# One transformer block on one core: an order of its own for the end of the work, and one copy moved

## The diff under test

Two things in the list, and one in who does what.

The end is written out by hand. From the last pv on: evac, round 3, oT, round 4, yT, round 5, proj, norm2, rounds 6 and 7, h2, round 8, h2_split, route, pick 0 to 3, up_end 0 to 4, down 8, gated, turn_end 0 to 2, turn, down_end. Each round is headed by its gate where that is not yet in the list. Against before: proj and norm2 stand ahead of round 6, gates 6 to 8 behind norm2, h2 ahead of round 8, pick ahead of up_end 0, turn behind the last turn_end. (The planner's loops that made the end are gone; up to round 2 and for all other work the list is the same but for k_set.)

Gates 1 to 5 of chunk LAST go to GpSimd, at 384 columns; gates 6, 7 and 8 stay on VectorE (`vector_gates`).

k_set of chunk 1 becomes ripe 18.0 after k and not 5.2: it stands between maximum 78 and maximum 79, not between 52 and 53.

```diff
-        elif kind == "h2":
-            plan.extend([("h2_split", a), ("route", a)])
-            for f in range(1, FC + 1):
...
-            plan.extend([("up_end", 0), *(("pick", a, i) for i in range(4)), *(("up_end", i) for i in range(1, EP))])
-            plan.extend([("down", LAST, FC), ("gated", LAST), ("turn_end", 0), ("turn", LAST)])
-            plan.extend([*(("turn_end", i) for i in range(1, ET)), ("down_end",)])
...
-            side.append((now + 5.2, ("k_set", a)))
+            side.append((now + (18.0 if a == CHUNKS[2] else 5.2), ("k_set", a)))
...
+    left = [f for f in range(1, FC + 1) if ("vin", LAST, f) not in plan]
+
+    def rounds(n):
+        for f in left[:n]:
+            if ("gate", LAST, f) not in plan:
+                plan.append(("gate", LAST, f))
+            plan.extend([("vin", LAST, f), ("down", LAST, f - 1)])
+        del left[:n]
+
+    u = order[-1]
+    rounds(1)
+    plan += [("oT", u)]
+    rounds(1)
+    plan += [("yT", u)]
+    rounds(1)
+    plan += [("proj", u), ("norm2", END)]
+    rounds(2)
+    plan += [("h2", END)]
+    rounds(1)
+    plan += [("h2_split", END), ("route", END)]
+    rounds(len(left))
+    plan += [*(("pick", END, i) for i in range(4)), *(("up_end", i) for i in range(EP))]
+    plan += [("down", LAST, FC), ("gated", LAST), *(("turn_end", i) for i in range(ET)), ("turn", LAST), ("down_end",)]
...
+    vector_gates = [("gate", LAST, f) for f in range(FC // 2 + 2, FC + 1)]
+    gate_no = {x: n for n, x in enumerate(x for x in plan if x[0] == "gate" and x not in vector_gates)}
...
-                elif kind == "gate" and x[1] != LAST:
+                elif kind == "gate" and x not in vector_gates:
                     c, f = x[1:]
+                    w = width[c]
...
-                    gp.tensor_tensor(sl[:, f, :], sl[:, f, :], comb_wide[:, f - 1, :], ALU.mult).then_inc(gated_up, 1)
+                    gp.tensor_tensor(sl[:, f, 0:w], sl[:, f, 0:w], comb_wide[:, f - 1, 0:w], ALU.mult).then_inc(gated_up, 1)
...
-                elif kind == "gate" and x[1] == LAST:
+                elif kind == "gate" and x in vector_gates:
...
-                    elif c == LAST:
-                        v.wait_ge(gated_last, f)
+                    elif ("gate", c, f) in vector_gates:
+                        v.wait_ge(gated_last, vector_gates.index(("gate", c, f)) + 1)
```

More of the change, by code:

```diff
@@ L285, in adaln_attention_moe_kernel @@
     plan += [("pv", len(blocks) - 1), ("evac", order[-1])]
[L286 to L296, removed]
+    assert {x[1][:2] for x in side + smalls + vins} <= {("gate", LAST), ("vin", LAST)} and not st["down"]
+    left = [f for f in range(1, FC + 1) if ("vin", LAST, f) not in plan]
[19 more added lines that the diff above has]
+    plan += [("down", LAST, FC), ("gated", LAST), *(("turn_end", i) for i in range(ET)), ("turn", LAST), ("down_end",)]
     kinds = ("cond", "gates", "hT", "q", "k", "v", "oT", "yT", "proj", "h2", "route", "combT", "turn",
@@ L314, in adaln_attention_moe_kernel @@
     in_m = {x: n for n, x in enumerate(x for x in plan if x[0] in ("max", "shift", "vin", "up_end"))}
-    gate_no = {x: n for n, x in enumerate(x for x in plan if x[0] == "gate" and x[1] != LAST)}
+    vector_gates = [("gate", LAST, f) for f in range(FC // 2 + 2, FC + 1)]
+    gate_no = {x: n for n, x in enumerate(x for x in plan if x[0] == "gate" and x not in vector_gates)}
     norms = [x for x in plan if x[0] in ("norm", "norm2")]
```

## The program it belongs to

```python
h = _layernorm(x) * (1 + ca) + sa
x = x + ga * attention(h)          # 16 heads of 8, one shared k and v head, causal softmax
h = _layernorm(x) * (1 + cb) + sb
g = sigmoid(h @ gate_w.T)          # 16 experts, the top 4, their gates made to sum to 1
routed = sum over experts e of combine[:, e] * ((silu(h @ win[e]) * (h @ vin[e])) @ wout[e])
shared = (silu(h @ ws_in) * (h @ vs_in)) @ ws_out
x = x + gb * (shared + routed)
```

## Where the time went without the edit

| | us |
|---|---|
| median of 3 runs | 406.76 |
| lowest and highest of them | 405.55 and 408.6 |
| the profiled execution, its own time | 406.49 |
| its span (first to last instruction) | 404.8 |
| TensorE matmuls busy | 368.9 (91%) |
| VectorE busy | 276.9 (68%) |
| ScalarE busy | 226.1 (56%) |
| GpSimd busy | 92.1 (23%) |
| mean granted TensorE clock | 0.97 |

### One profiled run, no edit

How to read it: one execution, slowest core, us unless ns; L and a number is a source line. 1 busy time by engine, 2 the same in 40 slices (tenths; PEclk the granted TensorE clock), 3 DMA queues, 4 the chain that set the end, 5 groups by cost and what they waited for, 6 DMA issues and landing times.

```text
span 404.8 us, 6101 instructions
## 1 busy us (share of the span) xinstructions
PE 368.9 (91%) x2137; PEld 179.2 (44%) x2137; DVE 276.9 (68%) x665; ACT 226.1 (56%) x409; POOL 92.1 (23%) x123
## 2 busy tenths in 40 slices
PE   7978989699999998999899999999979999888965
PEld 7753334334472443436444332334623543254544
DVE  4699755999959989854578366998588880131652
ACT  1312567457587553537753386766856554789231
POOL 6239103604101395003260000042054000000000
PEclk9896799999999998999999999999999999999998
DMA  8540144012305300340110000000080000004000
GB/s 197 116 120 16 53 95 139 24 30 51 80 2 126 88 2 0 102 112 26 34 47 2 1 28 1 2 2 0 5 207 3 0 2 2 27 2 130 30 0 26
DMA packets 24157, 19.46 MB, mean 48 GB/s; under 512 B 7152, under 2 KB 20880, under 8 KB 24128
## 3 DMA queue, kind: packets, MB, share of 16 engines
q1 hardware_dynamic: 23712, 18.69, 18.5%
q10 hardware_dynamic: 416, 0.39, 0.3%
HBM read 11.22 MB, written 1.17 MB: 31 GB/s over the span
## 4 chain that ended last, share of the span: by engine, by line
PE 68%; DVE 21%; ACT 5%; issue 4%; POOL 2%; POOLq 0%; DVEq 0%; ACTq 0%
PE bank L955 63%; DVE mn L834 12%; DVE sl L945 2%; PE bank L1131 1%; ACT pr L682 1%; PE bank L992 1%; DVE shift L846 1%; ACT L682 1%; ACT L686 1%; PE bank L1039 1%; DVE q_left L811 1%; DVE stat L872 1%; DVE q_left L799 0%; DVE xn L759 0%; POOL rstd L557 0%
## 5 line engine op out<-in xcount | busy, mean ns | idle before, releaser
L682 ACT ACTIVATE pr<-bank 128x512 f32<-128x512 f32 x288 | 161.2, 600 | 110.3 <-PE bank L955 109.1
L834 DVE TENSOR_REDUCE mn<-bank 128x1 f32<-128x512 f32 (+3 forms) x304 | 185.3, 653 | 38.3 <-PE bank L955 37.6
L955 PE MATMUL bank<-ka,qa 96*128 96x128 bf16 (+3 forms) x576 | 109.8, 282 | 10.6 <-DVE mn L834 7.1
L955 PE MATMUL bank<-qa,ka 98*128 98x512 bf16 x288 | 108.5, 389 | 1.7 <-ACT pr L682 1.0
L955 PE MATMUL bank<-pr,va 128*32 128x512 f32 x576 | 78.5, 617 | 0.0
L955 PEld LDWEIGHTS bank<-ka,qa 96*128 96x128 bf16 x576 | 46.7, 99 | 61.7 <-DVE mn L834 30.1
L955 PEld LDWEIGHTS bank<-qa,ka 98*128 98x128 bf16 x288 | 27.9, 100 | 80.9 <-ACT pr L682 43.2
L955 PE MATMUL bank<-hT_parts,up_parts 128*128 128x512 f32 (+1 forms) x216 | 61.3, 412 | 1.2 <-ACT sl L686 1.1
L631 POOL TENSOR_TENSOR sl<-sl,comb_wide 128x512 f32<-128x512 f32 x24 | 29.9, 1278 | 75.0 <-DMA comb_wide<-comb_rows 43.9
L955 PEld LDWEIGHTS bank<-hT_parts,up_parts 128*128 128x128 f32 x216 | 38.6, 190 | 12.1 <-issue 2.7
L945 DVE TENSOR_TENSOR sl<-sl,bank 128x512 f32<-128x512 f32 (+1 forms) x36 | 23.4, 651 | 23.4 <-PE bank L955 19.8
(11 more groups left out here) (140 smaller groups left out, 266.9 us busy)
## 6 DMA issues: line engine op xcount, KB each, us to landing
comb_wide<-comb_rows SPq DMA_DIRECT2D x24, 256.0 KB, 5.3
qa<-q_marks SPq DMA_DIRECT2D x4, 768.0 KB, 5.6
qa<-qp SPq DMA_DIRECT2D x18, 128.0 KB
comb_wide<-comb_rows SPq DMA_DIRECT2D x8, 192.0 KB, 3.9
xs<-in_L_attn_x SPq DMA_DIRECT2D x4, 256.0 KB, 4.1
qa<-qp SPq DMA_DIRECT2D x12, 64.0 KB
out_x<-xs SPq DMA_DIRECT2D x3, 256.0 KB, 2.3
sl<-in_L_ffn_e_win SPq DMA_DIRECT2D x1, 512.0 KB, 3.9
```

Of the source, the lines that this page charges most:

```text
L682: act.activation(pr[:, n % NPB, g, :], s_bank[in_s[x] % NS][:, :], ACT.Exp, scale=SCALE).then_inc(s_read, 1)
L834: v.tensor_reduce(mn[:, place[u] % 2, part, h:h + n], m_bank[k % NM][:, 0:n * w].rearrange("p (n w) -> p n w", w=w), AX.X, ALU.max, negate ...
L955: return pe.matmul(out, lhsT, rhs, start=start, stop=stop, skip_group_check=True)
```

## Timing with the edit

New time over old: 0.9872, so faster.

| | before | after |
|---|---|---|
| median of the runs shown, us | 407.67 (4 runs) | 405.76 (4 runs) |
| lowest and highest | 405.55 and 408.6 | 401.53 and 458.58 |
| ratio after to before | | 0.9872, 95% interval 0.9826 to 0.9918 |

A forecast was written before the change was run, and what follows sets the result against it. TensorE carries the chain of waits over most of the span, VectorE in places, and the end has no overlap. -2.83 - 1.5 + 0.5 = -3.83 gave 402.66 from 406.49, 402.9 as a median, range 401.3 to 404.9.

The forecast's parts named there:

- the case of 402.4: Near 91 us, the copies of k cost nothing at their later place, total 402.4 us; chance 0.14.
- The order of the end: After the last scores, the new order of proj, pick and turn brings down_end 2.83 us earlier.
- after the norm: Behind the last norm, VectorE's six operations are late next, so up_end begins at 388.87, before 389.19.
- the pick: Under the table load, pick ahead of product 0 lets block 4 start earlier; mixing 0 gains 1.57 us, 0.36 included.
- the turn: In the last mixing, turn placed last lets mixing 1 follow mixing 0 at 393.70, before 396.89.
- Gates on GpSimd without a price: In 371.8 to 377.2 us, GpSimd's gates do not slow VectorE's products; bound 1 us.
- Worth nothing by itself: In the last chunk's rounds, freeing VectorE of 5 x 0.55 us gains nothing, as TensorE sets the pace.
- Proj earlier: At the end, one round fewer ahead of proj starts it 1.35 us earlier, of which 0.32 to 0.36 are left.
- The clock of down_end: At down_end, with gaps before block 4 and the last transposes gone, the clock stays full: 2.1 us, 1.5 less.
- The copy of k: Moved from near 75 us to about 91.5: gain 0 at the old place, cost 0.5 us at the new.
- as before: Near 75 us, split_max's cast waits out GpSimd's subtraction and ends at 76.74 exactly as before, gain 0.
- My rival of a fall: In up_end or down_end, the clock falls once all the same, costing up to 1.5 us: 404.4; chance 0.28.

The follow-up runs named there:

- experiment 5: Changed kernel with the pick put back behind up_end 0: down_end at +16.27 us behind the last oT division, 1.26 us later than the whole change.
- experiment 6: Changed kernel with the turn put back between turn_end 0 and turn_end 1: down_end 1.55 us later, taking 3.57 us.
- experiment 7: Changed kernel with proj and norm2 put back behind round 6, h2 still ahead of round 8: up_end and down_end 0.03 to 0.04 us earlier.
- experiment 4: Changed kernel with all eight gates of the last chunk on VectorE: from proj on 0.18 to 0.20 us later, ratio to before 0.9941.
- Experiment 8: Changed kernel with all eight gates of the last chunk on GpSimd and product 6 ahead of xn: median 402.8 us, ratio to before 0.9855.
- experiment 2: Kernel before with only the copy of k for chunk 1 moved: ratio to before 1.0002.
- the later splits: Kernel before with GpSimd's second and third weight splits moved behind norm2 of the first chunk: ratio 0.9967; also in a combined kernel, ratio 0.9816.
- the second of after: Second profile of the unmodified changed kernel, taken when it was run again: its own time 407.85 us, span 406.1.
- experiment 1: Changed kernel run again as it is: median 405.89 us of 8 runs against 407.39 before, ratio 0.9916.

## Review

### Why the prediction was right or wrong

**The forecast** was 402.9 as a median beside 406.76, a saving of 3.85 us or 0.9%, with 401.3 to 404.9 around it. The ratios 0.9872 and 0.9916 put it at 5.2 and 3.4 us, the medians of all runs at 1.9 and 1.5. The medians of all runs (405.76, 405.89) lie above the range, those of before also above the 406.76 that the forecast started from (407.67, 407.39). By the ratios the size of the change was right; the absolute median was not. The starting point explains 0.9 and 0.6 us of that, and the rest is saving that the median of all runs doesn't show. Part of the agreement is luck: the end gained 4.86 us where -2.83 and -1.5 had promised 4.33, and falls of the clock ahead of the end, for which the sum has no term, took some of it back, 1.8 us near 75 us in the profile shown. In the chances the case of 402.4 has 0.14 in one place and 0.13 in the sum, which changes nothing.

**The order of the end** was right step by step, and 0.5 us too small (3.3 measured, 2.83 forecast). The terms: after the norm -0.35 at up_end (forecast -0.32); the pick, 1.26 by experiment 5; the turn, 1.55 by experiment 6. Of the 0.5, 0.26 stood at the table load: h2 itself came 0.11 earlier than forecast, the round between h2 and route took 1.29 and not the 1.35 I had put in, and the expert scores were through sooner. Another 0.2 came at down_end, as the nine transposes ran through.

**Gates on GpSimd without a price** was right: the products ran at 0.55 beside them, and GpSimd was free 6.6 us ahead of the norm. The price was argued from 27 products "beside GpSimd's gates"; in the trace of before only 8 of these 27 met a gate in time, and these took 0.675 to 0.689 us, so the conclusion stands on fewer cases. "Worth nothing by itself" was 0.2 us off.

**Proj earlier.** I had 1.35 gained at proj and 0.32 left at up_end, with VectorE's six operations behind the norm as what comes next. The price was right, the account was not: experiment 7 shows that with proj where it was, the same 0.35 arrives. By experiment 4, 0.18 of them are GpSimd's gates; the rest goes with h2 ahead of round 8. Moving work ahead on TensorE while its followers were put behind the norm on VectorE gained nothing in sum. Experiment 8 shows what lay there: 1.75 us.

**The clock of down_end** was right in this place: 2.17 us in all nine profiles with the turn last, and 3.57 again with the turn in between. As a gain to count on it is smaller than 1.5, since in one of four profiles with the old place of the turn the fall came earlier, in up_end, where it cost 0.16 us (experiment 2). The reason given was in part wrong: the gap before block 4 was there in experiment 5 without a fall.

**The copy of k** was right at both places: 0 near 75 us, because the cast waits out GpSimd's instruction (forecast end 76.74, measured 76.77), and +0.40 at its new place (forecast +0.5). The step that failed is "as before" for TensorE. I followed VectorE, found that nothing moved behind 76.7, and did not ask what TensorE does meanwhile. It gets its work sooner, up to the shift of unit 9, and then stands still there once, for 2.13 us; before, the same stretch had two waits, of 1.77 and 0.63 us. In seven of seven such profiles the clock fell, and units 2 to 3 took 1.1 to 2.0 us more than with the wait filled. It fell in two of three with the copy in its old place as well, so that the move makes the fall likelier is not shown; with the waits shortened by the later splits it fell in none of two. My rival of a fall was the right mechanism, looked for only in the last 20 us.

**Left open.** In 300 to 320 us the clock fell in some profiles and not in others, among them the second of after (0.83 over these 20 us) and not that of before; 3.3 of the 6.2 us that it spent ahead of the end lie there. GpSimd's gates hold the split of the maxima there, so the same remedy may fit. It wasn't tried. Why the clock fell at down_end in three profiles of the old order and in up_end in a fourth is open too.

### What to carry to other kernels

When two engines lock each other out, moving the blocked instruction only brings the next one to the same door; move or shorten the one that holds it, and look in every queue for what comes next. When work is drawn ahead on one engine, read what its followers stand behind on the others: here the gates and products behind the norm cost 1.75 us, which moving the gates to GpSimd and product 6 ahead of the norm gave back. And compare such kernels stretch by stretch from fixed marks, since falls of TensorE's clock come and go between executions (the eight of experiment 1 had mean clocks from 0.954 to 0.979 and took 408.41 to 401.33 us), cost 1 to 3 us each here and can hide or feign a change of 1%. Look for such a fall in the whole stretch, not only where the last profile had it: in experiment 2 down_end ran at full clock because the fall had come some 9 us ahead of it.

### What the runs showed of the hardware that I had not expected

Around the end of a standstill of TensorE of 2.1 us inside a dense stretch its clock fell to 1.2 GHz for 3.4 or 6.8 us, in all seven profiles that had it. In the one profile with fourteen passes of no use put into the wait the clock stayed full, and the stretch took 1.1 to 2.0 us less. And one execution of the changed kernel ran with a mean granted clock of 0.747 and took 458.58 us, where the others took 401 to 408; it is the same program, the clock was near 0.75 in all long stretches of it, and the cause is unknown.
